# Unused transposes paced by the steps of a norm, and bias products moved ahead of one pair of turned tokens

## The edit

Behind the first 18 unused transposes stand new ones: three after each second statistics step of the first four tiles, four once those are aggregated. The four transposes of the vectors come after these. The eight unused transposes behind the vectors become four that wait for the inverse deviation and four that wait for VectorE's first normalised tile. Ahead of the first key product, three more wait for the first low part of the key weights, and the last eight become three that wait for the low part of the first turned tokens. The query's shift products stand ahead of `("X", 3)`, the third pair to be turned, instead of `("X", 2)`, the fourth.

```diff
             pe.wait_ge(ready, 5)
             keep_busy(18)
+            for t in range(2, HT + 1, 2):
+                pe.wait_ge(stat_part, t)
+                keep_busy(3)
+            pe.wait_ge(stats_done, HT)
+            keep_busy(4)
             pe.wait_ge(vec_in, 16 * 4)
             for i in range(4):
                 mm = pe.transpose(ps_c[:, i * DC:(i + 1) * DC], vec_rows[:, i, :], ident[0:DC, 0:DC])
             mm.then_inc(vec_turned, 1)
-            keep_busy(8)
+            pe.wait_ge(rstd_made, 1)
+            keep_busy(4)
+            pe.wait_ge(z_done_d, 1)
+            keep_busy(4)
...
                 if tile == ("K", 0, 0):
                     shift_columns(1)
                     keep_busy(4)
+                    pe.wait_ge(w_split_d, 1)
+                    keep_busy(3)
                     order_columns(1)
-                    keep_busy(8)
+                    pe.wait_ge(low, AT["X", 0] + 1)
+                    keep_busy(3)
                     pe.wait_ge(w_split_d, DC)
-                if tile == ("X", 2):
+                if tile == ("X", 3):
 
                     pe.wait_ge(qk_bias_made, 1)
                     shift_columns(0)
```

## The program it belongs to

```python
def _L0_gnn_ref(x, adj_matrix, edge_attr_matrix, ln1_g, ln1_b, ...):   # B, S, D, H = 8, 1024, 256, 8
    nx = _ln(x, ln1_g, ln1_b)
    q = (nx @ wq + bq).reshape(b, s, H, HD).transpose(0, 2, 1, 3)
    k = (nx @ wk + bk).reshape(b, s, H, HD).transpose(0, 2, 1, 3)
    v = (nx @ wv + bv).reshape(b, s, H, HD).transpose(0, 2, 1, 3)
    ...
    scores = jnp.einsum('bhqd,bhkd->bhqk', q, k) / np.sqrt(HD) + bias
    attn = jax.nn.softmax(scores, axis=-1)
```

## Baseline

| | |
|---|---|
| time, median of 3 runs | 447.19 us (445.13 to 449.53) |
| the profiled execution's own time, and the span of its slowest core (core 2) | 446.75 us, 444.9 us |
| spans of cores 0 to 7 | 442.7, 441.4, 444.9, 444.3, 442.9, 442.0, 442.1, 443.8 us |
| mean granted TensorE clock of cores 0 to 7 | 0.997, 0.997, 0.989, 0.990, 1.000, 1.000, 0.997, 0.997 |
| granted clock of core 2 from 8.50 to 14.60 us, and from 15.40 to 100 us | 0.50, 1.00 |
| TensorE busy on core 2 | 430.4 us, 97% of the span |

### Profiler output for the unedited kernel

How to read it: one execution, slowest core, us unless ns; L and a number is a source line. 1 busy time by engine, 2 the same in 40 slices (tenths; PEclk the granted TensorE clock), 3 DMA queues, 4 the chain that set the end, 5 groups by cost and what they waited for, 6 DMA issues and landing times.

```text
span 444.9 us, 9675 instructions; the slowest of 8 cores (441.4 to 444.9 us)
## 1 busy us (share of the span) xinstructions
PE 430.4 (97%) x3786; PEld 385.6 (87%) x3786; DVE 346.7 (78%) x712; ACT 279.9 (63%) x486; POOL 121.4 (27%) x209
## 2 busy tenths in 40 slices
PE   7989999999999999999999999999999999999995
PEld 6877778888888787898989998899998899988995
DVE  4668999999999988766766877567775777758776
ACT  4628899999999787716264763534354655546552
POOL 0521063022022130340001777023530054301453
PEclk8899999999999999999999999999999999999998
DMA  7587740110129401422043312400000000000001
GB/s 173 164 189 163 158 93 36 49 50 2 50 59 272 64 15 43 170 96 94 2 154 119 96 48 65 81 0 1 0 1 0 2 1 2 1 0 3 24 25 47
DMA packets 18829, 29.08 MB, mean 65 GB/s; under 512 B 3544, under 2 KB 13152, under 8 KB 18784
## 3 DMA queue, kind: packets, MB, share of 16 engines
q1 hardware_dynamic: 18768, 28.46, 24.5%
q10 hardware_dynamic: 16, 0.00, 0.0%
HBM read 21.11 MB, written 1.05 MB: 50 GB/s over the span
## 4 chain that ended last, share of the span: by engine, by line
PE 82%; DVE 6%; DMA 3%; POOL 3%; ACT 2%; issue 2%; SPq 1%; DVEq 0%; ACTq 0%
PE heads_ps_t L1721 11%; PE heads_ps_o L1737 6%; PE heads_ps_s L1695 5%; PE att_ps_t L499 5%; PE att_ps_o L403 5%; PE att_ps_o L405 4%; PE att_ps_o L404 4%; PE att_ps_s L403 4%; PE att_ps_s L405 4%; PE att_ps_s L404 4%; PE mlp_ps_o L2042 2%; PE mlp_ps_o L2041 2%; PE mlp_ps_o L2040 2%; DMA q_stack<-mask 2%; PE mlp_ps_h L2040 2%
## 5 line engine op out<-in xcount | busy, mean ns | idle before, releaser
L1630 ACT ACTIVATE heads_prob<-heads_score,heads_row_min 128x1024 f32<-128x1024 f32 x64 | 73.6, 1149 | 15.9 <-DVE heads_row_min L1827 14.6
L1827 DVE CUSTOM_DVE_ANT_0 heads_score<-heads_ps_s,bias_bias 128x1024 f32<-128x1024 f32 x64 | 77.7, 1215 | 2.6 <-PE heads_ps_s L1695 2.5
L1721 PEld LDWEIGHTS heads_ps_t<-ident,heads_prob 128*128 128x128 f32 x512 | 57.9, 140 | 13.9 <-issue 4.8
L1721 PE MATMUL heads_ps_t<-ident,heads_prob 128*128 128x128 f32 x512 | 68.3, 276 | 1.7 <-ACT heads_prob L1630 0.9
L345 ACT ACTIVATE att_prob_hi<-att_ps_t 128x512 fp32r<-128x512 f32 x48 | 26.1, 596 | 49.8 <-PE att_ps_t L499 49.8
L1695 PE MATMUL heads_ps_s<-k_stack,q_stack 96*128 96x512 f32 x128 | 44.6, 429 | 2.4 <-DMA k_stack<-mask 1.4
L1084 POOL TENSOR_TENSOR bias_bias<-bias_bias,bias_edges 128x1024 f32<-128x1024 f32 x8 | 19.2, 2395 | 98.2 <-DVE bias_bias L1070 98.2
L1833 DVE COPY heads_probT<-heads_ps_t 128x512 f32<-128x512 f32 x64 | 44.0, 688 | 2.1 <-PE heads_ps_t L1721 1.7
L403 PE MATMUL att_ps_o<-v_hi,att_prob_hi 128*128 128x256 f32 x144 | 41.7, 289 | 0.0
L404 PE MATMUL att_ps_o<-v_lo,att_prob_hi 128*128 128x256 f32 x144 | 40.1, 279 | 0.0
L405 PE MATMUL att_ps_o<-v_hi,att_prob_lo 128*128 128x256 f32 x144 | 40.1, 278 | 0.0
(11 more groups left out here) (352 smaller groups left out, 1162.6 us busy)
## 6 DMA issues: line engine op xcount, KB each, us to landing
bias_bias<-adj SPq DMA_DIRECT2D x8, 512.0 KB, 4.7
mask<-adj SPq DMA_DIRECT2D x4, 1024.0 KB, 6.1
dir_adj_sb<-adj_turned SPq DMA_DIRECT2D x8, 512.0 KB, 3.8
k_stack<-mask SPq DMA_DIRECT2D x12, 256.0 KB, 4.6
q_stack<-mask SPq DMA_DIRECT2D x6, 384.0 KB, 7.0
mask<-L_gnn_w SPq DMA_DIRECT2D x2, 1024.0 KB, 10.3
x_a<-x SPq DMA_DIRECT2D x4, 256.0 KB, 5.0
out<-x_a SPq DMA_DIRECT2D x8, 128.0 KB, 1.7
```

Source lines behind the costliest of these rows:

```text
L1630: act.activation(prob[n % 2][:], score[n % 3][:], ACT.Exp, bias=row_min[n % 3][:], scale=-1.0, accum_out=sums[g % 3][:, h:h + 1]).then_inc ...
L1721: mm = pe.transpose(bank("turn", n, k)[:, c * P:(c + 1) * P], prob[n % 2][:, at:at + P], ident[:])
L1827: dve.tensor_tensor_reduce(score[n % 3][:], ps_s[n % 2][:], bias.bias[g % 2][:], 1.0, 3.0e38, ALU.add, ALU.min, row_min[n % 3][:]).then_in ...
```

## On the chip

Run time stayed within half a per cent, down by 0.31%.

The changed kernel takes 445.14 us (median of 20 runs) against 446.79 us (20 runs): ratio 0.9969, 95% interval 0.9955 to 0.9983, or some 1.4 us of 446.8. The profiled execution took 445.88 us, with spans of cores 0 to 7 of 442.8, 442.5, 441.9, 442.6, 441.0, 441.5, 444.1 and 441.2 us and mean granted clocks of 0.997 or 0.998 on all eight.

A forecast was written before the change was run, and what follows sets the result against it. TensorE's clock on the slowest core was taken as the bound in the first 20 us. Core 2 gains 2.50 us (444.9 to 442.4), other cores then near 442.9; 2.0 us off 447.2 gives 445.2 us, range 443.2 to 447.4.

The forecast's parts named there:

- The time: Whole kernel: 2.0 us off 447.2, to 445.2 us; chance 0.89 of ending within 1%.
- The slow cores: First turned token to first key product: core 2 needs 6.10 us, core 4 3.60; core 2 gains 2.50 us.
- It reaches the end: After the key product: cores starting it later end later by about as much, so nearly all the gain reaches the end.
- The step that failed: Ahead of turned tokens: ten unused transposes on statistics, eight on the norm leave no such idle time; core 2 gains 2.50 us.
- the term that was put at nothing: Query bias products, 0.95 us on core 7: move into an idle time where one exists, cost nothing elsewhere.
- The forecast's rows: TensorE timelines before, ahead of the turned tokens: core 2 idles 1.70 us, core 4 1.48, core 7 waits 1.61.
- The shorter group ahead of the key product: Right ahead of the first key product: five unused transposes fewer; no separate gain given, named as a possible clock loss.
- The way to end slower: Shorter key group or new waits let the clock fall on a core that kept it; slower by over 1%: chance 0.04.
- The price given: Clock falling on a core that had kept it costs the same 2.5 us there, 449.7 us.

## Afterwards

### Why the prediction was right in its time, and where a step failed

Main cause: the time before was mostly set by cores on which TensorE's clock had fallen, in the profiled execution to 0.50 (1.2 GHz) within the first 20 us, and the change mostly keeps it up. In the kernel before, 80 of 416 core executions had a mean granted clock under 0.9955, and in 38 of 52 executions the slowest core was one of them; the eight executions without such a core have a median of 445.3 us, the other 44 of 446.7 us. In the changed kernel it is 5 of 144, and the time is 0.9969 (0.9955 to 0.9983) of before. Taking the unused transposes behind the first 18 out of the changed kernel brought the fall back (54 of 88) and the time to 1.0018.

- **The time.** 445.2 us was forecast, 445.14 measured. The forecast took 2.0 us off; measured were 1.4 by the ratio and 1.65 by the medians. That the two times agree within 0.1 us is luck: the forecast started from 447.2 us, the median of three executions, and 20 gave 446.79.
- **The slow cores.** The forecast took from one slow core the 2.5 us by which it needed longer than a core that kept its clock, from the first turned tokens to the first key product. That distance went from 6.10 to 3.37 us on that core, and on every core it is now 3.4 to 3.6. This held.
- **It reaches the end.** From the first transposes of the attention to the end it is 409 to 410 us on all cores before and on seven after, so an earlier start is an earlier end. The eighth lost 1.46 us in one wait at 138 us, and so the profiled execution itself gained less, 446.75 to 445.88 us.
- **The step that failed** is where the gain was booked: the forecast gave it all to the small groups of unused transposes ahead of the first turned tokens, and of the query's bias products it said that they "move into an idle time where one exists and cost nothing elsewhere". With the groups alone the kernel took 447.54 us, 1.0003 (0.9978 to 1.0029): nothing gained. With the groups and the bias products moved it took 444.73 us, 0.9966 (0.9950 to 0.9982): all of it. So the term that was put at nothing is the moved products (the query's shift products): with the groups in place, moving them took the ratio from 1.0003 to 0.9966. They close an idle time ahead of the third pair of turned tokens, which costs in two ways. With the groups alone one core idled 1.46 us there, kept its clock, and needed 21.88 us from the first key product to the first transposes of the heads, where six others needed 20.3 to 21.0; the slowest core idled 1.23 us there, its clock was 0.50 for the next 3 us, and it needed 23.04. Lowered clocks are not all of it: with the groups alone 9 of 80 core executions were under 0.9955, and the slowest core was one of them in 6 of 10. The size is less sure than the sign: the whole change with the products put back took 445.37 us, 0.9988 (0.9966 to 1.0010). The forecast's rows held only the first idle place; the second, 1.00 and 1.15 us on two cores of the trace before, was put down as idle time that the products could use, with no gain from it and not as a second place to lose the clock.
- **A term left out.** Added unused transposes were taken to be free. At the start of the program one takes 0.21 us (18 in 3.80 us) where later eight take 1.09 us, so 28 of them run past the norm: the turned tokens start 0.05 to 1.32 us, in the mean 0.51 us, after they are ready, where it was 0.05 on seven cores and 2.22 on the eighth. On the slowest core of the profiled execution it is the 1.32 us, which may be part of why less than 2.0 us came off. A shorter first run is no cure: with 8 in place of 18 TensorE reached full speed later and the kernel took 447.32 us.
- **The shorter group ahead of the key product** needed no term of its own: without it, with the other two parts, the ratio is 0.9966.
- **The way to end slower** was a fall of the clock on a core that had kept it. The whole change shows low clocks on 5 of 144 core executions, each time on the slowest core, at up to 447.0 us. The small groups alone show them on 9 of 80, with 447.54 us and one core at 448.2 us in one execution. The price given, 449.7 us, is too high by its own rows: it put 2.5 us on top of the time, but the cores at full speed ended at 442.9 us at most, so 2.5 us more is 445.4 us of span, by estimate some 447 us of time (446.75 us went with a span of 444.9).

On the slow start, the Trainium skill, "TensorE: Matmul & The Clock Gate", Part 1: The HAM clock gate, says that "the default state is throttled, and activity releases the throttle". The trace agrees: eleven unused transposes in the stretch from 2 to 4 us, 19 from 4 to 6 us on a core that had sped up, though the granted clock reads 1.00 in both. The same section of the Trainium skill says that the moment of release depends on where the first matmul falls in a monitor's window, which runs on its own. The cores agree in that two with the same list speed up at different times, soon after 4 us and after 6 us; what decides it no run here shows.

Left open: why one core lost its clock after two idle times of 1.01 and 0.48 us while another kept it through one of 1.48 us, how the worth of the moved products divides into idle time and clock, where the clocks fell in the five low core executions of the changed kernel, and what the shorter group is worth by itself.

### What to carry to other kernels

When the slowest of several cores sets the time, compare the same stretch on every core before pricing an engine's work: here a part of the cores ran the same list of instructions at half speed. If unused work is meant to hold the clock, look for every idle place up to the point where the engine runs full, since closing the first alone gained nothing here, and in its trace the slowest core fell at the second. Useful work that can be moved into the idle place is the better filler, because it has to be done anyway; filler that runs before the clock is up costs more than filler later, here 1.97 us for eight transposes instead of 1.09.

### What the runs showed of the hardware

The granted clock in the records can read 1.00 while transposes run at little more than half their later pace: at the head of the program (11 in 2 us against 19), and over the whole of 2 to 10 us on one core where the first run was 8. An idle time of 1.0 to 2.5 us on TensorE was followed by 0.50 on some cores and by nothing on others; before, one core fell after 1.70 us, one after 1.01 and 0.48 us, and a third in the same execution held through 1.48 us. With a first run of 8 unused transposes and pauses of 0.7 to 1.7 us behind it, eight transposes that start at 7.3 to 8.6 us took 1.74 to 1.97 us on all cores; with a first run of 18 and ten more behind it they took 1.09 or 1.10 us on all. A run of 18 alone was not enough everywhere: before, a core that waited 1.61 us behind it still took 1.97 us for eight at 7.87 us, while the granted clock read 1.00.
